# One pool of PSUM banks and unsplit attention scores in a four-layer transformer with a gated readout

**Trace summary.** The page is one execution under the profiler, slowest core; times in us unless marked ns, Lnnn a source line. Parts: engine busy times, 40 slices in busy tenths (PEclk is TensorE's granted clock), DMA queues, the critical chain, the costliest instruction groups (busy, mean ns, idle before and its releaser), DMA issues.

```text
span 748.8 us, 15442 instructions; the slowest of 8 cores (726.7 to 749.6 us)
## 1 busy us (share of the span) xinstructions
PE 656.5 (88%) x4388; PEld 531.2 (71%) x4388; DVE 440.8 (59%) x968; ACT 410.2 (55%) x1083; POOL 218.3 (29%) x241
## 2 busy tenths in 40 slices
PE   0798999989889889989979989998979989999975
PEld 0587767768777777677868867776868767776854
DVE  4448566664637756763653557675462766676455
ACT  4575556455448556553546547564545647666231
POOL 2125333250233431432031434333022344341010
PEclk9989989687989989785998599996899899999998
DMA  8333320101222330111211222021031232000000
GB/s 217 129 111 94 89 85 2 57 29 57 80 97 63 95 98 13 39 48 57 63 57 57 92 91 86 5 83 57 1 119 57 91 93 85 2 31 1 20 1 13
DMA packets 14913, 48.03 MB, mean 64 GB/s; under 512 B 1797, under 2 KB 3714, under 8 KB 14834
## 3 DMA queue, kind: packets, MB, share of 16 engines
q1 hardware_dynamic: 14834, 47.06, 20.0%
HBM read 46.82 MB, written 0.23 MB: 63 GB/s over the span
## 4 chain that ended last, share of the span: by engine, by line
PE 67%; DVE 11%; issue 9%; ACT 7%; POOL 3%; DMA 1%; DVEq 0%; ACTq 0%; POOLq 0%; SPq 0%
PE turned L502 10%; PE proj L493 9%; PE scores L493 8%; PE proj L495 7%; PE proj L494 6%; PE attn L701 6%; PE scores L495 5%; PE scores L494 5%; PE scores L585 3%; DVE probs L991 2%; ACT probs L829 2%; DVE x_normed L954 2%; DVE probs L994 2%; PE proj L510 1%; PE proj L509 1%
## 5 line engine op out<-in xcount | busy, mean ns | idle before, releaser
L461 POOL TENSOR_TENSOR w_low<-stage,w_high 128x1024 fp32r<-128x1024 f32 x50 | 118.7, 2378 | 190.8 <-ACT w_high L815 190.8
L973 DVE TENSOR_REDUCE minus_max<-scores 112x1 f32<-112x375 f32 (+1 forms) x160 | 89.1, 560 | 118.6 <-PE scores L495 70.0
L829 ACT ACTIVATE probs<-scores,minus_max 112x112 f32<-112x112 f32 (+1 forms) x258 | 118.3, 470 | 70.5 <-DVE minus_max L973 35.4
L502 PE MATMUL turned<-ident,probs 112*125 112x112 f32 (+1 forms) x518 | 98.0, 317 | 18.6 <-DVE probs L991 10.7
L815 ACT ACTIVATE probsT<-turned 125x336 f32<-125x336 f32 (+1 forms) x146 | 65.3, 461 | 82.1 <-PE turned L502 81.2
L502 PEld LDWEIGHTS turned<-ident,probs 112*125 112x125 f32 (+1 forms) x518 | 74.1, 200 | 47.7 <-issue 43.9
L991 DVE TENSOR_SCALAR probs<-probs,row_sums_inv 112x375 f32<-112x375 f32 x128 | 82.9, 652 | 8.7 <-DVE row_sums_inv L982 0.8
L815 ACT ACTIVATE w_high<-stage 128x1024 fp32r<-128x1024 f32 x78 | 81.5, 1062 | 5.5 <-PE scores L495 2.8
L493 PE MATMUL proj<-hT_high,w_high 128*128 128x224 f32 x256 | 73.6, 287 | 10.1 <-ACT kT L815 2.6
L453 POOL TENSOR_TENSOR rstd<-var_eps,minus_half 112x1 f32<-112x1 f32 x30 | 19.3, 643 | 185.6 <-DVE var_eps L951 185.6
L494 PE MATMUL proj<-hT_low,w_high 128*128 128x224 f32 x256 | 71.5, 279 | 0.0
(11 more groups left out here) (162 smaller groups left out, 1436.2 us busy)
## 6 DMA issues: line engine op xcount, KB each, us to landing
stage<-weights SPq DMA_DIRECT2D x78, 512.0 KB, 3.4
values<-weights SPq DMA_DIRECT2D x4, 512.0 KB, 10.6
out_bias<-rows SPq DMA_DIRECT2D x12, 112.0 KB, 3.8
values<-ctx_t SPq DMA_DIRECT2D x2, 376.0 KB, 6.6
qT<-weights SPq DMA_DIRECT2D x1, 512.0 KB, 13.7
kT<-weights SPq DMA_DIRECT2D x1, 512.0 KB, 14.2
X<-x SPq DMA_DIRECT2D x1, 224.0 KB, 2.6
values<-rows SPq DMA_DIRECT2D x2, 112.0 KB
```

What stands on the lines that cost most here:

```text
L461: nc.gpsimd.tensor_tensor(WL[:, slot_of(n), :], stages[stage_of(n)], WH[:, slot_of(n), :].bitcast(F32), ALU.subtract) \
L502: return nc.tensor.transpose(o, src, ident[0:n, 0:n])
L829: last = nc.scalar.activation(P[:, m % P_RING, c * n:c * n + n], SC[bank][0:T, c * n:c * n + n], ACT.Exp, bias=nb[:, bank, c:c + 1], scale ...
L973: nc.vector.tensor_reduce(nb[:, bank, 0:heads], SC[bank][0:T, 0:heads * n].rearrange("p (c t) -> p c t", c=heads), AX.X, ALU.min).then_inc ...
```

**Old kernel.**

| what | value |
|---|---|
| timed runs | 741.35, 749.42, 785.29 us; median 749.42 |
| span of the profiled execution | 748.8 us (749.6 us for core 3 in the list of cores) |
| spans of the 8 cores | 726.7 to 749.6 us |
| mean granted TensorE clock, by core | 0.889 to 0.927 |
| TensorE matmuls | 656.5 us, 88%, 4388 instructions |
| VectorE | 440.8 us, 59%, 968 |
| ScalarE | 410.2 us, 55%, 1083 |
| GpSimd | 218.3 us, 29%, 241 |

**Computes.**

```python
for i in range(4):                                  # x: 16 x 112 x 256, context: 16 x 375 x 192
    h = ln(x); q, k, v = split(h @ w_qkv[i])        # 16 heads of 64
    x = mha(q, k, v) @ w_sa_o[i] + b_sa_o[i] + x
    h = ln(x); q = h @ w_q[i]; k, v = split(context @ w_kv[i])
    x = mha(q, k, v) @ w_ca_o[i] + b_ca_o[i] + x
    h = ln(x)
    x = gelu(h @ w_ff1[i] + b_ff1[i]) @ w_ff2[i] + b_ff2[i] + x
tok = context @ W_proj + b_proj
routed = softmax(x @ tok.T / 16) @ tok
p, n = ln(x), ln(routed)
u = sigmoid([p, n] @ W_u + b_u); r = sigmoid([p, n] @ W_r + b_r)
cand = tanh([r * p, n] @ W_n + b_n)
return ln((1 - u) * x + u * cand)
```

**Change tried.** Cut to its core:

- The cross-attention scores are one plain float32 matmul a head; keys and queries are no longer split. Two heads, on rows 0 to 63 and 64 to 127, are issued one after the other into two neighbouring banks, and minimum, exponential, transposes and copies are done for the pair. The self-attention scores alternate between the row halves in the same way.
- The product with the low rest of the context weights (64 rows) is issued apart for most K and V jobs, two at a time on the two row halves.
- The eight banks are one pool; every job names its bank, and every engine has its own list of all jobs of all layers.
- The layer norm's scale and shift are applied by rows before the transpose; one copy and one subtraction split the result.
- The first weight blocks and the context come in parts; 40 transposes run on TensorE before the first job; the first stages lie in the buffer of the probabilities.
- The gates take plain float32 matmuls on unsplit weights, u and the candidate by rows.
- GpSimd makes low parts in four pieces of 256 columns. Transposed probabilities go back into the buffer that they came from.

```diff
-SLOT = {"sa_v": 0, "ca_q": 0, "sa_q": 2, ... "l1_r": 0, "l1_n": 1, "l1_p": 10, "l1_u": 11}
+SLOT = {"sa_q": 0, "ca_q": 0, "sa_k": 2, ... "ca_k": 8, "ca_v": 10, "l1_p": 10}
-K_RING, Q_RING, P_RING, PT_RING, RS_RING = 4, 4, 4, 4, 6
+K_RING, P_RING = 5, 5
+WARM_UPS = 40
+PE_WORDS = (
+    "va.0.0.0:0 v.0.0.0 v.0.0.2:1 v.0.0.4:2 v.0.0.1:3 v.0.1.5:4 turn.0.1:0 k.0.0:2 k.0.1:5 v.0.1.4:6 turn.0.0:0 "
...
-    PJ, SC, TR, OA = bank_pair("proj"), bank_pair("scores"), bank_pair("turned"), bank_pair("attn")
+    ps = es.enter_context(nc.psum_tensor("ps", [128, 8, 512], F32))
...
+def apart(job):
+    kind, l = job[:2]
+    return kind == "v" and l > 0 or kind == "k" and (l > 0 or job[2] % HP >= 4)
...
                 elif kind == "ss":
+                    for c in range(4):
+                        for a in range(2):
+                            rows = slice(64 * a, 64 * a + 64)
+                            last = nc.tensor.matmul(ps[0:T, bank + a, c * T:(c + 1) * T], qT[rows, 4 * half + c, tt],
+                                                    kT[rows, 4 * half + c, tt], start=True, stop=True)
...
                 elif kind == "s":
-                    three(SC[SC_USE[job][0]][0:T, 0:SP], qzh[rows, qs, :], qzl[rows, qs, :], Kh[rows, ks, :], Kl[rows, ks, :],
-                          True, True).then_inc(ready[kind], 1)
+                    for a in range(2):
+                        rows, ks = slice(64 * a, 64 * a + 64), (l * 2 * HP + p) % K_RING
+                        last = nc.tensor.matmul(ps[0:T, bank + a, 0:S], qT[rows, h2, b * T:(b + 1) * T], KX[rows, ks, 0:S],
+                                                start=True, stop=True)
+                    last.then_inc(ready[kind], 1)
...
+                elif kind == "kr":
+                    for a in range(2):
+                        hp = 2 * i + a
+                        _, rl = wcols("ca_k", 1, hp % HP * 128, 128)
+                        last = nc.tensor.matmul(ps[:, bank_of(("k", l, hp)), 0:SP], rl[64 * a:64 * a + 64, :],
+                                                rest_half(b, a, slice(0, SP)), start=False, stop=True)
...
-                    dve.wait_ge(k_high, ACT_NTH[job])
-                    nc.vector.tensor_tensor(Kl[:, ks, :], o[:, 0:SP], Kh[:, ks, :].bitcast(F32), ALU.subtract) \
-                        .then_inc(emptied, 1)
+                    await_product(dve, job)
+                    nc.vector.tensor_copy(KX[:, (l * 2 * HP + hp) % K_RING, :], o[:, 0:SP]).then_inc(freeing(job), 1)
...
+                elif kind == "s":
+                    dve.wait_ge(ready[kind], PE_NTH[job])
+                    nc.vector.tensor_reduce(nb[:, bank // 2, 0:2], ps[0:T, bank:bank + 2, 0:S], AX.X, ALU.min) \
+                        .then_inc(max_ready, 1)
...
-                    nc.gpsimd.tensor_tensor(WL[:, slot_of(n), :], stages[stage_of(n)],
-                                            WH[:, slot_of(n), :].bitcast(F32), ALU.subtract) \
-                        .then_inc(w_split[stage_of(n)], 1)
+                    if norm_due:
+                        pool.wait_ge(ln_xn, norm_due)
+                    for c0 in range(0, BLK, PIECE):
+                        cc = slice(c0, c0 + PIECE)
+                        last = nc.gpsimd.tensor_tensor(WL[:, slot_of(n), cc], stages[stage_of(n)][:, cc],
+                                                       WH[:, slot_of(n), cc].bitcast(F32), ALU.subtract)
+                    last.then_inc(w_split[stage_of(n)], 1)
...
+            pe.wait_ge(consts_set, 3)
+            for _ in range(WARM_UPS):
+                turn(ps[:, 7, 0:128], ident[:, :], 128)
```

More of the change, by code:

```diff
@@ L26 @@
 BLK = 1024
+HALF = 512
+PIECE = 256
 PHASES = 3
@@ L32 @@
 EPS = 1e-5
-LN_G, LN_B = 0, 2 * EVENTS
-FF_V = 4 * EVENTS
+FF_V = 0
 L1_V = FF_V + 8 * L
[L38 to L44, removed]
+NCOLS = L1_V + 4
+ROW_G, ROW_B, ROW_OUT = range(3)
+SLOT = {"sa_q": 0, "ca_q": 0, "sa_k": 2, "ca_o": 2, "sa_v": 4, "ff_1": 4, "sa_o": 6, "ff_2": 6, "ca_k": 8, "ca_v": 10, "l1_p": 10}
@@ L127 @@
[L127 to L161, removed]
@@ L164, in jobs_of @@
[L164 to L177, removed]
@@ L178 @@
-POOL_ORDER = engine_order(START_POOL, LAYER_POOL, GATES_POOL)
-def name_of(job):
-    return job[:4] if job[0] == "y" else job
+        return [("y", l, OUTPUT[kind], b) for b in range(B)]
+    if kind in ("sa_q", "sa_k"):
+        return [("qk", l, hp) for hp in range(4 * i, 4 * i + 4)]
+    if kind in ("ca_q", "ff_1"):
+        return [("q" if kind == "ca_q" else "f", l, j) for j in range(2 * i, 2 * i + 2)]
+    if kind == "sa_v":
+        return [("sv", l, b, i) for b in range(B)]
+    if kind == "ca_v":
+        return [("vr", l, b, t) if l else ("v", l, b, 2 * t + i) for b in range(B) for t in range(KT)]
@@ new lines, in users, with parsed @@
+    if l or i:
+        return [("kr", l, hp) for hp in range(HP) if hp % 4 // 2 == i]
+    return [("k", l, hp) for hp in range(2 * HP) if hp % HP // 4 == i]
+PE_WORDS = (
[49 rows of a table added]
+ACT_WORDS = (
[32 rows of a table added]
+DVE_WORDS = (
[43 rows of a table added]
+POOL_WORDS = (
[8 rows of a table added]
+SP_WORDS = (
[9 rows of a table added]
+WIDE = ("ss", "st", "s", "t")
+def parsed(words):
+    jobs, bank = [], {}
+    for word in words.split():
+        name, _, at = word.partition(":")
+        job = tuple(int(x) if x.isdigit() else x for x in name.split("."))
+        jobs.append(job)
+        if at:
+            bank[job] = int(at)
+    return jobs, bank
@@ new lines, with holder_of @@
+PE_ORDER, BANK = parsed(PE_WORDS)
+ACT_ORDER, DVE_ORDER, POOL_ORDER, SP_ORDER = (parsed(words)[0] for words in (ACT_WORDS, DVE_WORDS, POOL_WORDS, SP_WORDS))
+def holder_of(job):
+    if job[0] == "y":
+        return job[:4]
+    if job[0] == "p":
+        return "ot", job[1], CA, job[2] // 4
+    if job[0] == "sp":
+        return "ot", job[1], SA, job[2]
+    if job[0] == "ub":
+        return "gs", "u", job[1]
+    if job[0] in ("gs", "gi", "ta"):
+        return ("gs",) + job[1:3]
+    if job[0] == "gp":
+        return "gs", "n", job[1]
+    if job == FIRST_V:
+        return ("va",) + job[1:]
+    return job
@@ L191, in numbered, with holdings @@
         count[job[0]] = count.get(job[0], 0) + 1
-        nth[name_of(job)] = count[job[0]]
+        nth[job[:4] if job[0] == "y" else job] = count[job[0]]
     return nth
-def banks(order, kinds):
-    use = {}
+def holdings(order):
+    held, before, last, uses = {}, {}, {}, [0] * 8
     for job in order:
-        if job[0] in kinds and name_of(job) not in use:
-            use[name_of(job)] = (len(use) % 2, len(use) // 2)
-    return use
+        if job not in BANK:
+            assert job[0] in ("kr", "vr") or holder_of(job) in held, job
+            continue
+        bank = BANK[job]
+        taken = (bank, bank + 1) if job[0] in WIDE else (bank,)
+        uses[bank] += 1
+        before[job] = sorted({last[b] for b in taken if b in last})
+        held[holder_of(job)] = bank, uses[bank]
+        for b in taken:
+            last[b] = bank, uses[bank]
+    return held, before
 def of_kinds(order, *kinds):
@@ L257, in check_order, with softmax_at, softmax_of @@
+def softmax_at(n):
+    lay, i = divmod(n, SOFTMAXES)
+    return ("ss", lay, i) if i < 4 else ("s", lay, i - 4)
+def softmax_of(job):
+    return job[1] * SOFTMAXES + job[2] + (0 if job[0] in ("ss", "st", "sp") else 4)
+def check_order():
+    at = {job: n for n, job in enumerate(PE_ORDER)}
     for l in range(L):
         for n in range(6):
-            assert at["sp", l, 3] < at["v", l, 1, n] and (l == 0 or at["p", l - 1, HP - 1] < at["v", l, 0, n])
-        for hp in range(K_RING * (l > 0)):
-            assert at["s", l - 1, 2 * (hp + 2 * HP - K_RING) + 1] < at["k", l, hp]
@@ L277, in check_order @@
-    after = {job: n for n, job in enumerate(DVE_ORDER)}
-    assert after["hh",] < after["gr",] < after["gu",] < after["gn",]
-    assert all(after["norm", EVENTS - 1, b] < after["rt", b] for b in range(B))
-    for words in (("gs.r.0", "gs.r.2"), ("gs.u.0", "gs.u.2"), ("gs.r.2", "gn.2"), ("gn.2", "gn.0")):
-        assert [word for word in GATES_PE.split() if word in words] == list(words)
-    low = of_kinds(DVE_ORDER, "w") + of_kinds(POOL_ORDER, "w")
-    assert sorted(W_AT[job[1:]] for job in low) == list(range(len(WEIGHTS)))
@@ L286 @@
-check_order()
+            assert l == 0 or max(at["p", l - 1, p] for p in range(HP)) < at["v", l, 0, n]
+            assert l == 0 or at["p", l - 1, 2 * HP - 1] < at["v", l, 1, n]
+        for n in range(4):
+            assert at["sp", l, n // 2 * 2 + 1] < at["v", l, 1, n]
+            assert l == 0 or at["p", l - 1, 2 * HP - 1] < at["sv", l, n // 2, n % 2]
+        for hp in range(2 * HP):
+            g = l * 2 * HP + hp - K_RING
+            assert g < 0 or at["s", g // (2 * HP), g % (2 * HP)] < at["k", l, hp]
@@ new lines, in check_order @@
+    used = {"ss": "sp", "s": "p"}
+    for m in range(P_RING, L * SOFTMAXES):
```

(222 more changed lines are left out.)

984 lines of the change are left out of this document (473 added, 511 removed), and 170 rows, old and new, of tables (ACT_WORDS, DVE_WORDS, LAYER_ACT, LAYER_DVE).

**Effect.** The kernel now needs 29.0% less time.

The kernel takes 529.99 us (529.42 to 530.81, 4 runs) where the kernel before takes 749.86: a ratio of 0.710, with a 95% interval of 0.705 to 0.714. That is 220 us less, and 140 us less than was forecast. In some executions the cores of one die show a lower granted clock and the time is some per cent longer; such executions (785.29 us of the kernel before is one) are left out where times are compared in the experiments.

A forecast was written before the change was run, and what follows sets the result against it. TensorE was taken to bound the kernel; 37 us from cross-attention scores, 12 from self-attention scores, 9 from context rests and 20 from ends and waits sum to 78 us, or 671 us; predicted 670 us, range 632 to 708.

The forecast's parts named there:

- busy 78 of 80 us at a clock of 0.57: Layer 0's cross-attention: TensorE busy 78.3 of 80 us at granted clock 0.57, so TensorE work removed is time removed nearly in full.
- the two ends and the waits for the normed rows: First and last 20 us, and normed rows: parted loads, gates by rows and a wait-filling order should give 20 us together.
- The overlap of the two row halves: Cross-attention scores: paired heads on two row halves overlap, an unsplit head costs about 0.74 us, 0.47 us less at low clock.
- the term had 37: Cross-attention scores: unsplit, overlapping heads save about 37 us over 128 heads, mostly at the high clock.
- The self-attention scores: Self-attention scores, 31.6 us of records: the same overlap of row halves gains some 12 us.
- Pairing the context rests: Low-rest products for the context's keys and values: pairing most of them gains some 9 us.
- The strongest way to the other side: Row halves do not overlap: unsplit heads cost 13 us more over 128 heads, other pairings give nothing; about 755 us.
- VectorE would hold some of the gain back: Late window: VectorE, at 77% busy, may hold back some of the 78 us; no size given.

**Why the prediction was wrong.**

The direction was right, the size was not: 670 us with a range of 632 to 708 was forecast, and 530 us measured. The 220 us have three causes of about equal size. By the slowest cores of the two traces they are about 76 us of TensorE's clock, 76 us of its work and 68 us of its idle time; the prediction had nothing, 58 and 20 for these. So more than half of the 140 us that it missed is the clock, and a third is idle time.

**The step that failed was to treat the clock as given.** The forecast read "busy 78 of 80 us at a clock of 0.57" as a stage bound by TensorE's work, priced savings at the mix of clocks of the kernel before, and gave the clock itself no term. But the clock was an effect of the schedule. In the kernel before it fell from 2.4 to 1.2 GHz within 4 us after 49 of 52 waits of TensorE of 2 us and more, and after 50 of 162 waits of 1 to 2 us. The stretches at half clock lasted up to 20.5 us, and one in the cross-attention 68 us without a break in the work; each core spent 106 to 167 us at half clock. The change leaves 1 to 7 us. Two kinds of run show that the waits bring the clock down. Products of an identity put into waits of the kernel before made it 4% faster (720 us, ratio 0.961) although TensorE did more. And waits put into the kernel after brought half-clock stretches back in each of three runs: by the reordering told next, and by four waits of 1.6 to 1.9 us in the cross-attention, which cost 13.4 us where the heads of a pair are on two row halves and 26.4 us where both are on one. Why one stretch reached 68 us stays open.

**The waits were sized too small.** The forecast had 20 us for the two ends and the waits for the normed rows. TensorE's idle time went from 89.7 to 21.2 us: 15 us less at the two ends and 54 us less in the middle of the span. Moving the K and V jobs that fill the layer norms behind the transposes, and nothing else, made the kernel after 45 us slower (574.6 us): 25 us of waits and 18 us by the clock. A sum over the waits in the trace of before (26.4 us for normed rows, 9.6 and 6.8 for divided probabilities, 6.7 for a copy on ScalarE, 5.1 for a weight block's low part, 4.7 for split queries) was at hand and was not made. What stood behind most of the long ones was overlooked as well: of the 52 waits of 2 us and more, 48 ended with a division or a normed row block on VectorE that took over 1.3 us, and all 219 such operations ended within 0.6 us after a subtraction of GpSimd for a weight block that they overlapped. That subtraction took 2.4 us; the kernel after makes it in pieces of 0.77 us, and has no wait of 2 us in the middle of the span; how much of the gain is due to the pieces and how much to the new orders was not tried apart.

**The overlap of the two row halves came as forecast, and its gain was a little larger.** A pair of heads was put at 0.74 us at full clock, and took 0.71. But the head of before costs 0.69 us at full clock, not half of the 1.21 us of the low clock, so the scores gave 43 us, where the term had 37. The self-attention scores were put at 12 us; with both heads of a pair on one row half they have 12.1 us more busy time. That kernel took 580.5 us, 50.5 us more. The two halves overlapping is the whole of TensorE's gain on the cross-attention scores: with three split products a head, but paired, the kernel took 527.4 us. Pairing the context rests was put at 9 us; from the starts of all K and V products of the context, brought to full clock, they took 134 us before and 122 after on one core (an estimate).

The strongest way to the other side, that the halves do not overlap, did not come. The Trainium skill (TensorE: Matmul & The Clock Gate, Part 3, "The mechanism") says that matmuls on different row groups of the array run at the same time; the traces agree, with 0.71 us for a pair on two halves and 1.35 us on one. The price of that way was off too: it had an unsplit head at least 0.1 us dearer than a split one, and unpaired it took 0.68 us against 0.69. That VectorE would hold some of the gain back was not seen either: its busy time fell from 440.8 to 384.8 us while TensorE rose to 96% of the span.

Left open: how much each of the pool of banks, the unsplit keys and queries (64 splits on VectorE, 128 operations on GpSimd fewer), GpSimd's smaller pieces and the lists of orders took from the waits for probabilities, normed rows and queries. The 40 transposes at the start and the parted loads were not tried alone; together the start fell from 11.6 us without a product to work from 1.9 us on.

**What to carry to other kernels.**

Read the granted clock of each stretch before pricing work in it: full busy time at half clock is not a bound but a loss that may vanish with a wait of 1 to 2 us somewhere before it. For each long wait, look whether the operation that ends it took longer than its like, and what ran beside it. Make three sums for a kernel bound by TensorE, idle time, time lost to half clock, and work at full clock, and ask of a change what it does to each. Put matmuls with a contraction of 64 on both row halves, in adjacent places of the order; here that paid with and without a split. An order that leaves independent products for the waits of a layer norm paid twice, in idle time and in clock.

**What the runs showed of the hardware.**

- Waits of 1 to 2 us could be enough for a fall to half clock, and waits of 2 us nearly always were: in the kernel before the clock fell after 50 of 162 and 49 of 52 of them. With waits of 1.6 to 1.9 us put into the cross-attention it fell after 32 of 32 where both heads of a pair read one row half, and after 19 of 32 where they read two. The Trainium skill (TensorE: Matmul & The Clock Gate, Part 1, "What's actually happening") has the clock set by how busy TensorE has lately been; by that rule a core that is always busy should come back soon. The runs agree for dense work (3.4 us on two row halves) and not for the cross-attention of before, where TensorE was busy without a break and stayed at half clock for up to 20.5 us on seven cores and for 68 us on one.
- Products of one row half do not hold up those of the other, even where the program has three for one before three for the other: the records start in twos, and six passes of 376 columns took 0.60 us. The Trainium skill (the same page, Part 3, "The mechanism") has matmuls start and end in program order; in this trace their starts are not in that order, and the measurement decides.
- A GpSimd operation can hold up one of VectorE. VectorE's division of 112 x 375 probabilities (128 of them on core 3) took 642 ns in the mean before and 419 ns after, but the median hardly moved, 415 and 407 ns. The difference is in 25 divisions of up to 2745 ns before, against 4 of up to 961 ns after; all 29 overlapped a GpSimd operation (mean 2379 ns for a weight block before, 767 ns for a piece after), and the ten longest ended 0.21 to 0.22 us after its end. Another 20 divisions before overlapped one and stayed under 500 ns. That smaller pieces alone would remove the waits was not tried.
